# Reordering corrections, squared sums, edge copies and adding stores in a normalise-and-window kernel

## What was changed

The lists of steps are reordered. In `ROUND_BOTH`, `fix` goes right behind `window`, `ssq` behind the second `keep`, and GpSimd's adding store becomes a step of its own, `add`, which stands behind `edges`. Window, correction and squares of chunk 6 are put at the end of the round of chunk 3, and its other steps are spread over the last round. In the first part of `ROUND_LAST`, chunks 5 and 6 of image 0 no longer go tile by tile with six short logs and exponentials but as image 1's chunks do (`dens`, `nums`, `logs`, `ratio`, one log over three tiles), and `add` follows `edges`. In the rounds of image 1, `ssq`, `energy` and `edges` of chunk c+2 go ahead of `logs` of chunk c. Of the very last chunk, two denominators' own-channel products run ahead of the numerators of the chunk before, in banks of their own (`ahead`).

```diff
--- before.py
+++ after.py
@@ -181,6 +181,8 @@
     READS = ((0, 1, 2, 3, 4, 5, 6), (6, 5, 4, 0, 1, 2, 3))
     STAGED = (4, 5, 6)
     END = CHUNKS - 1
+    LAST = CHUNKS * B - 1
+    WIDE = END - 1
     EDGES, EDGE_N = edge_rows(C)
     LOWROW = P // 2
     EDGE_K = LOWROW + EDGE_N
@@ -515,6 +517,18 @@
         s_out = sem("last_out_written")
         s_last = sem("last_out_stored")
 
+        def den_bank(done, n):
+
+            if done == LAST:
+                return (ps_m[0], ps_p, ps_m[1])[n][:, 0:CPX]
+            return (ps_dens[:, n, :] if done >= WIDE else ps_den[(KT * done + n) % 2])[:, 0:CPX]
+
+        def logged(done, n):
+
+            if done < WIDE:
+                return KT * done + n
+            return KT * WIDE + done - WIDE + (n if done == LAST else min(n, 1))
+
         def wait(eng, s, value):
 
             if value > 0:
@@ -538,24 +552,24 @@
             "ssq:0 energy:0 project:0.1 keep:0.1 edges:0 low:0 square:1 fix:1 project:0.2 keep:0.2 ssq:1 energy:1 edge:0 "
             "edges:1 low:1 window:0@2 project:1.0 keep:1.0 project:1.1 keep:1.1 project:1.2 keep:1.2 window:1@2 edge:1",
         ) + tuple(
-            f"tile:{c}.0 tile:{c}.1 tile:{c}.2 window:{c + 2} square:{c + 2} quotient:{c}.0 quotient:{c}.1 quotient:{c}.2 "
-            f"project:{c + 2}.0 keep:{c + 2}.0 fix:{c + 2} ssq:{c + 2} project:{c + 2}.1 energy:{c + 2} keep:{c + 2}.1 "
-            f"edges:{c + 2} project:{c + 2}.2 keep:{c + 2}.2 "
-            + f"low:{c + 2} " + (f"window:{END} square:{END} " if c == END - 3 else "")
-            + f"window:{c + 2}@2 edge:{c + 2}" for c in range(END - 2)) + (
-            f"project:{END}.0 keep:{END}.0 fix:{END} ssq:{END} project:{END}.1 energy:{END} keep:{END}.1 edges:{END} "
-            f"project:{END}.2 keep:{END}.2",)
+            f"tile:{c}.0 tile:{c}.1 tile:{c}.2 window:{c + 2} fix:{c + 2} square:{c + 2} quotient:{c}.0 quotient:{c}.1 "
+            f"quotient:{c}.2 project:{c + 2}.0 keep:{c + 2}.0 project:{c + 2}.1 keep:{c + 2}.1 ssq:{c + 2} energy:{c + 2} "
+            f"edges:{c + 2} project:{c + 2}.2 keep:{c + 2}.2 add:{c} low:{c + 2} "
+            + (f"window:{c + 2}@2 edge:{c + 2}" if c < END - 3 else f"window:{END} fix:{END} square:{END}")
+            for c in range(END - 2)) + (
+            f"project:{END}.0 keep:{END}.0 energy:{END} project:{END}.1 keep:{END}.1 ssq:{END} window:{END - 1}@2 "
+            f"project:{END}.2 keep:{END}.2 edge:{END - 1} edges:{END}",)
 
         A, Z = END - 2, END - 1
         ROUND_LAST = (
             f"moments1 tile:{A}.0@1 quotient:{A}.0@1 tile:{A}.1@1 gather norm1 fix:0 square:0 quotient:{A}.1@1 "
-            f"tile:{A}.2@1 ssq:0 energy:0 edge:{END}@1 quotient:{A}.2@1 edges:0 tile:{Z}.0@1 square:1 fix:1 "
-            f"tile:{Z}.1@1 quotient:{Z}.0@1 window:{END} quotient:{Z}.1@1 tile:{Z}.2@1 edge:0 quotient:{Z}.2@1 ssq:1 "
-            f"energy:1 edges:1 tile:{END}.0@1 quotient:{END}.0@1 tile:{END}.1@1 quotient:{END}.1@1 tile:{END}.2@1 "
-            f"quotient:{END}.2@1 fix:2 square:2",
-        ) + tuple(f"dens:{c} nums:{c} logs:{c} energy:{c + 2} edge:{c + 1} ssq:{c + 2} edges:{c + 2} ratio:{c} "
+            f"tile:{A}.2@1 ssq:0 energy:0 edges:0 quotient:{A}.2@1 edge:{END}@1 add:{A}@1 dens:{Z}@1 nums:{Z}@1 square:1 "
+            f"logs:{Z}@1 fix:1 window:{END} ratio:{Z}@1 edge:0 ssq:1 energy:1 edges:1 add:{Z}@1 dens:{END}@1 nums:{END}@1 "
+            f"logs:{END}@1 ratio:{END}@1 add:{END}@1 fix:2 square:2",
+        ) + tuple(f"dens:{c} " + (f"ahead:{END} " if c == END - 1 else "")
+                  + f"nums:{c} ssq:{c + 2} energy:{c + 2} edges:{c + 2} logs:{c} edge:{c + 1} ratio:{c} add:{c} "
                   f"fix:{c + 3} square:{c + 3}" for c in range(CHUNKS))
-        BY_CHUNK = ("low", "square", "window", "fix", "ssq", "energy", "edges", "edge", "tile", "quotient", "dens", "nums", "logs", "ratio")
+        BY_CHUNK = ("add", "ahead", "low", "square", "window", "fix", "ssq", "energy", "edges", "edge", "tile", "quotient", "dens", "nums", "logs", "ratio")
 
         def items(words, i):
             for word in " ".join(words).split():
@@ -694,7 +708,7 @@
                 elif what == "edges":
 
                     copy_edges(sp, i, c, EDGES if i < B else EDGES[0::2], s_e)
-                elif what == "ratio" and c == CHUNKS - 1:
+                elif what == "ratio" and CHUNKS * (i - 1) + c == LAST:
 
                     for kt in range(KT):
                         sp.wait_ge(s_out, kt + 1)
@@ -745,20 +759,14 @@
                     pool.wait_ge(s_stc, 16 * len(STAGED))
                     for r in ratios:
                         clear_pads(r, s_rz)
-                elif what == "quotient" and n == KT - 1:
+                elif what == "edges" and i == B:
+
+                    copy_edges(pool, i, c, EDGES[1::2], s_ep)
+                elif what == "add" and CHUNKS * (i - 1) + c < LAST:
 
                     done = CHUNKS * (i - 1) + c
                     pool.wait_ge(s_rat, KT * (done + 1))
                     pool.wait_ge(s_st[c], 16 * i)
-                    pool.dma_start(out_v[i - 1, c], ratio(done), accum_op=ALU.add).then_inc(s_acc[done % len(ratios)], 16)
-                elif what == "edges" and i == B:
-
-                    copy_edges(pool, i, c, EDGES[1::2], s_ep)
-                elif what == "ratio" and c < CHUNKS - 1:
-
-                    done = CHUNKS * (i - 1) + c
-                    pool.wait_ge(s_st[c], 16 * i)
-                    pool.wait_ge(s_rat, GM + KT * (c + 1))
                     pool.dma_start(out_v[i - 1, c], ratio(done), accum_op=ALU.add).then_inc(s_acc[done % len(ratios)], 16)
                 elif what == "read" and i < 0:
 
@@ -925,7 +933,7 @@
                             act.wait_ge(s_rz, len(ratios) * 2)
                         wait(act, s_acc[done % len(ratios)], 16 * (done // len(ratios)))
                     r = ratio_tile(done, n)
-                    nc.scalar.activation(r, pixels(ps_den[m % 2][:, 0:CPX]), ACT.Ln, bias=tinyc[:, :],
+                    nc.scalar.activation(r, pixels(den_bank(done, n)), ACT.Ln, bias=tinyc[:, :],
                                          scale=float(WINDOW_W)).then_inc(s_ln, 1)
                     act.wait_ge(s_ln, m + 1)
                     nc.scalar.activation(r, r, ACT.Exp, scale=-1.0).then_inc(s_rec, 1)
@@ -934,20 +942,20 @@
 
                     done = CHUNKS * (i - 1) + c
                     act.wait_ge(s_acc[done % len(ratios)], 16 * (done // len(ratios)))
-                    if c == CHUNKS - 1:
+                    if done == LAST:
                         for n in range(KT):
                             r = ratio_tile(done, n)
                             act.wait_ge(s_den, KT * done + n + 1)
-                            nc.scalar.activation(r, pixels(ps_dens[:, n, 0:CPX]), ACT.Ln, bias=tinyc[:, :],
+                            nc.scalar.activation(r, pixels(den_bank(done, n)), ACT.Ln, bias=tinyc[:, :],
                                                  scale=float(WINDOW_W)).then_inc(s_ln, 1)
-                            act.wait_ge(s_ln, GM + c + n + 1)
+                            act.wait_ge(s_ln, logged(done, n + 1))
                             nc.scalar.activation(r, r, ACT.Exp, scale=-1.0).then_inc(s_rec, 1)
                         return
                     act.wait_ge(s_den, KT * (done + 1))
                     r = ratio_all(done)
                     nc.scalar.activation(r, all_pixels(ps_dens), ACT.Ln, bias=tinyc[:, :],
                                          scale=float(WINDOW_W)).then_inc(s_ln, 1)
-                    act.wait_ge(s_ln, GM + c + 1)
+                    act.wait_ge(s_ln, logged(done, KT))
                     nc.scalar.activation(r, r, ACT.Exp, scale=-1.0).then_inc(s_rec, 1)
 
             act.wait_ge(s_zero, 3)
@@ -1268,17 +1276,18 @@
                 elif what == "ratio":
 
                     done = CHUNKS * (i - 1) + c
-                    dve.wait_ge(s_num, KT * (done + 1 if c < CHUNKS - 1 else done))
-                    dve.wait_ge(s_rec, GM + c + (1 if c < CHUNKS - 1 else 0))
+                    if done < LAST:
+                        dve.wait_ge(s_num, KT * (done + 1))
+                        dve.wait_ge(s_rec, logged(done, KT))
                     for n in range(KT):
-                        if c == CHUNKS - 1:
+                        if done == LAST:
                             dve.wait_ge(s_num, KT * done + n + 1)
-                            dve.wait_ge(s_rec, GM + c + n + 1)
+                            dve.wait_ge(s_rec, logged(done, n + 1))
                         r = ratio_tile(done, n)
                         nc.vector.scalar_tensor_tensor(r, pixels(ps_num[n][:, 0:CPX]), TINY, r, ALU.add,
                                                        ALU.mult).then_inc(s_rat, 1)
-                        if c == CHUNKS - 1:
-                            dve.wait_ge(s_rat, GM + KT * c + n + 1)
+                        if done == LAST:
```

(44 more changed lines are left out.)

## The computation

```python
def _L1_conv_ref(x):                        # window of 5 along the width, of 20 along the channels
    s = box_sum(box_sum(x, 1, 1), 2, 5)
    num = box_sum(s * s, 3, 20)
    d = box_sum(box_sum(box_sum(x * x, 1, 1), 2, 5), 3, 20)
    norm = c0[:, None] * c1[None, :]        # how many rows and columns a window covers
    return jnp.nan_to_num(num / (d * norm[None, :, :, None]), nan=1.0)

# _gn: normalisation of each image over 32 groups of channels
x = x + _L0_conv_ref(_gn(x), ...)           # shifted and plain 1x1 products with gates: gives "x1"
x = x + _L1_conv_ref(_gn(x))                # x: (16, 56, 56, 384) float32
```

## The kernel as it stood

| what | us |
|---|---|
| time, median of 3 runs (lowest, highest) | 309.05 (307.19, 310.29) |
| the profiled execution's own time | 307.44 |
| span of its slowest core (cores: 301.0 to 305.6) | 305.6 |
| TensorE (PE) busy | 257.7 (84%) |
| VectorE (DVE) busy | 226.2 (74%) |
| ScalarE (ACT) busy | 198.5 (65%) |
| GpSimd (POOL) busy | 78.2 (26%) |

### Profiler output for the unedited kernel

One profiled execution on the slowest core, in us unless ns is written; L12 is line 12 of the kernel. 1 busy time (PEld: TensorE's weight loads), 2 busy tenths in 40 slices (PEclk: granted clock), 3 DMA queues, 4 the chain that ended last, 5 costly groups with the idle time before them and its releaser, 6 DMA issues.

```text
span 305.6 us, 4051 instructions; the slowest of 8 cores (301.0 to 305.6 us)
## 1 busy us (share of the span) xinstructions
PE 257.7 (84%) x1260; PEld 135.3 (44%) x1260; DVE 226.2 (74%) x445; ACT 198.5 (65%) x386; POOL 78.2 (26%) x133
## 2 busy tenths in 40 slices
PE   0087999899999999999999997987958678899960
PEld 0065566455555556645545443543523323444420
DVE  2668459558755836567989798989978869999760
ACT  3534243575656667559887768686677978999540
POOL 5934700033120316301232210411020214232210
PEclk9999559999999997999999999999997999999995
DMA  7999920557988163491347567266700639778793
GB/s 220 279 314 279 179 74 6 180 133 189 230 240 254 53 212 95 167 290 46 97 138 155 131 128 196 17 141 136 195 9 11 79 59 174 131 123 125 123 149 114
DMA packets 25138, 44.85 MB, mean 147 GB/s; under 512 B 5850, under 2 KB 19640, under 8 KB 25117
## 3 DMA queue, kind: packets, MB, share of 16 engines
q1 hardware_dynamic: 20109, 33.53, 37.8%
q0 software_dynamic: 5008, 11.07, 23.8%
HBM read 13.46 MB, written 19.45 MB: 108 GB/s over the span
## 4 chain that ended last, share of the span: by engine, by line
PE 29%; DVE 27%; issue 16%; DMA 11%; SPq 9%; ACT 5%; POOL 1%; DVEq 0%; ACTq 0%; POOLq 0%
PE ps_md L1434 21%; DVE sums L1230 7%; DMA stg<-in_xP 5%; SPq L643 4%; DMA edge<-sums 4%; DVE sums L1207 3%; DMA sh<-hl 2%; DVE hl L1230 2%; SPq L591 2%; PE ps_p L1377 2%; SPq L649 2%; DVE w L1266 1%; PE ps_md L1338 1%; DVE xin L1278 1%; DVE edge L1259 1%
## 5 line engine op out<-in xcount | busy, mean ns | idle before, releaser
L1434 PE MATMUL ps_md<-hl,w 128*128 128x448 f16 (+1 forms) x378 | 80.0, 356 | 1.4 <-DVE w L1165 1.4
L1434 PE MATMUL ps_md<-sh,w 128*128 128x448 f16 (+3 forms) x294 | 63.5, 355 | 2.0 <-ACT x L887 2.0
L591 POOL DMA_DIRECT2D sh<-hl x84 | 40.4, 492 | 90.3 <-PE ps_md L1434 74.9
L1434 PEld LDWEIGHTS ps_md<-hl,w 128*128 128x128 f16 x378 | 37.0, 99 | 38.0 <-DVE w L1165 2.7
L1434 PEld LDWEIGHTS ps_md<-sh,w 128*128 128x128 f16 (+1 forms) x294 | 28.5, 98 | 28.9 <-ACT x L887 2.6
L887 ACT ACTIVATE x<-ps_md,yb 128x448 f32<-128x448 f32 x42 | 26.4, 628 | 21.8 <-PE ps_md L1434 16.1
L1327 PE MATMUL ps_md<-sums,cst 128*128 128x448 f32 x60 | 27.6, 564 | 5.1 <-ACT stg L928 3.1
L1010 DVE BATCH_NORM_STATS2 st<-xin 128x6 f32<-128x448 f32 x27 | 15.1, 614 | 15.3 <-DMA xin<-in_xP 15.3
L1230 DVE TENSOR_TENSOR_SCAN sums<-xq 128x464 f32<-128x464 f32 x24 | 25.2, 1105 | 0.4 <-ACT xq L902 0.4
L892 ACT ACTIVATE squared<-x 128x448 bf16<-128x448 f32 x42 | 24.2, 577 | 1.3
L902 ACT ACTIVATE xq<-x,nb,rs 128x448 f32<-128x448 f32 x30 | 20.5, 747 | 0.0
(11 more groups left out here) (203 smaller groups left out, 448.6 us busy)
## 6 DMA issues: line engine op xcount, KB each, us to landing
out_xP<-x SPq DMA_DIRECT2D x13, 703.5 KB, 5.1
xin<-in_xP SPq DMA_DIRECT2D x9, 672.0 KB, 6.6
sh<-hl SPq DMA_DIRECT2D x84, 56.0 KB, 2.5
out_xP<-w POOLq DMA_DIRECT2D x5, 703.5 KB, 7.4
out_xP<-xin POOLq DMA_DIRECT2D x4, 703.5 KB, 7.3
out_xP<-stg POOLq DMA_DIRECT2D x4, 703.5 KB, 7.1
sums<-in_xP SPq DMA_DIRECT2D x4, 672.0 KB, 12.9
hl<-stg SPq DMA_DIRECT2D x3, 672.0 KB, 7.4
```

The costliest lines, as they stand in the source:

```text
L591: eng.dma_start(sh[row:row + EACH, SLOT[c], parts, 2:2 + CPX], hl[place:P:SHIFT_PERIOD, tiles, src_parts, a:a + CPX]).then_inc(ready[SLOT[ ...
L1434: last = nc.tensor.matmul(ps_m[m % 2][:, 0:CPX + e], w16[0:k_rows, i, f, wpart, n * P:(n + 1) * P], rhs, start=(t == 0), stop=(t == len(te ...
```

## Measured

New time over old: 1.0255, so slower.

The changed kernel takes 315.93 us (315.08 to 329.74) against 309.05 us before; the ratio is 1.0255, with a 95% interval of 1.0197 to 1.0313. It is slower by 2.5%, where 305.0 us was forecast.

The account below looks back on a forecast made before the run. TensorE and VectorE were taken as nearly full in the middle stage, VectorE as gapless in the last stage's steady part. Gains 0.8 + 1.2 + 3.0 = 5.0 us, less about 1, gave 309.05 - 4.0 = 305.0 us, range 301.5 to 308.8.

Parts of the forecast that it names:

- 0.8 us gained: Middle stage: the new order removes TensorE's 1.76 us gap; 0.2 us in each of four rounds, 0.8 us in all.
- wait for the copies stay: Middle stage: VectorE's work and its wait for the edge copies, 0.96 us in a round, were to remain unchanged.
- about 1 us for adds that now start close together and hold up a log through its buffer: Deduction from the 5.0 us of gains: closely spaced adding stores delay a log, costing about 1 us.
- The slower case that the forecast named: Last stage: adds of image 0's chunks 5 and 6 start a never-draining backlog; about 311 us; slower by over 1%: 0.09.
- 3.0 of 3.74 us: Between the stages: chunk 0's edge copies ahead of the add save 3.0 us of VectorE's 3.74 us idle.
- 1.37 us that the moments: Middle stage's end: ScalarE's last x1 writes come earlier, so 1.2 us of the moments' 1.37 us wait goes.
- ScalarE's new order gives nothing: Last stage's steady part: VectorE is busy without gaps, 6.6 us per chunk, so reordering ScalarE gains nothing.
- Two denominators put ahead in the last chunk: Last stage: they take about 1.6 us, delay chunk 5's numerators by a us, given back in the last chunk: 0.

## Afterwards

### Why the prediction was wrong

The main cause of the outcome, stated outright: the adding stores of 703.5 KB were moved behind the edge copies, where they run at the same time as these copies, and an add that has begun keeps them from the DMA engines until it is through. With the adds of both places issued early again, and all else of the change kept, the kernel took 0.9954 of the time before instead of 1.0255; with the adds moved alone in the old kernel it took 1.0175.

1. **In the middle stage, where image 1's first layer runs beside image 0's second, the forecast counted 0.8 us gained and let VectorE's "wait for the copies stay": this is the first step that failed.** The forecast priced the squared sums and corrections there and left the moved add out, so it put at nothing what cost most. The add of a chunk now starts with the edge copies of the chunk two further on. Two of VectorE's four waits rose from 0.9 and 0.8 us to 2.3 and 3.5 (medians of the cores; one fell, from 2.1 to 1.0), TensorE behind them idled up to 5.00 us, and its clock fell to 1.2 GHz for 3 to 7 us on all eight cores. The stage took 66.8 us instead of 63.8. With the adds put back there it took 62.5, and with the adds issued only when the copies had landed, 61.1. What the lower clock costs by itself was not separated from the waits.

2. **The forecast took off "about 1 us for adds that now start close together and hold up a log through its buffer": the mechanism was seen, its size and its victim were not.** GpSimd executes in order; it held the finished add of image 0's chunk 5 for 6.5 us, because the next edge copies, for which it had idled 9.29 us, stand ahead of it. So two adds started within 0.6 us and a third 6.3 us later. The log waited 0.44 us for its buffer. The edge copies of image 1's chunk 2 waited in full: VectorE lost 4.7 us (median) to them that were 0 before, and on six of the eight cores TensorE's clock fell to 1.2 GHz behind it. With that one add issued before those copies, the four steady chunks of image 1 took 27.2 us instead of 31.6: 4.4 us, not 1. The slower case that the forecast named (about 311 us, a backlog of adds that never drains) had the right cause for this stage, but the backlog drained after this one wait, and its loss came on top of the middle stage's.

3. **Between the stages the copies of chunk 0 go ahead of the add, for which the forecast counted 3.0 of 3.74 us: right in its mechanism, too large.** The wait is gone (median 3.3 us before, 0 after), and the stretch between the stages shrank from 21.2 to 18.9 us, by 2.3. With the adds moved alone in the old kernel, so without the one wide log and exponential over three tiles, it shrank by 3.3. In the changed kernel VectorE waits 0.81 us for the wide exponential of chunk 5, and TensorE runs the denominators at the lower clock level, six products in 4.08 us where 2.42 to 2.49 is usual (slowest core).

4. **Of the 1.37 us that the moments (the statistics' first step) wait at the stage's end, the forecast counted 1.2: the wait is gone, the time only in part.** VectorE goes straight from the edges into the moments. With the adds early, the middle stage took 62.7 us, 1.1 less than before, where 0.8 and 1.2 were counted; VectorE's work sets that stage, and it did not shrink. It even spread a little: the correction, put right behind the scan that it corrects, starts only when the scan has ended, and from the start of that scan to the start of the energy scan a round now takes 5.03 us instead of 4.88 on every core, which is about 0.5 us of the missing 0.9 over the stage.

5. **"ScalarE's new order gives nothing" in the last stage: it costs.** With squared sums ahead of each log, VectorE waits 0.2 us for each exponential. With the logs first again the four steady chunks took 26.4 us instead of 27.2, and the last stretch 16.5 instead of 17.3: 1.6 us together.

6. **Two denominators put ahead in the last chunk, counted as 0: nothing speaks against it, but it was not tested alone.** The last stretch took 17.3 us with the squared sums first and 16.5 with the logs first, 16.8 before.

So the gains were counted too large as well. With the adds of both places early, the stages of the trace come to 2.4 us less than before (1.1, 0.5 and 2.3 gained, 1.5 lost behind them), and the time fell by 1.1 us on that chip; the forecast's gains were 5.0 us.

The Trainium skill, page DMA: Bandwidth & Descriptors, section Queues, rings and completion order, says that each DMA engine takes turns between the queues that have work, and drains one whole packet, typically of 9 to 17 descriptors, before it switches. The trace fits this if the rows of 5.6 KB that the profile counts one by one are such descriptors: for 3 us all 97 of them recorded were of GpSimd's queue (93.0% of the engines' time) while copies of SyncE's queue stood issued, and in the 2.5 us behind the add 555 of 568 were of SyncE's. That the add, 128 rows or 8 for each of 16 engines, is one such turn on each engine is inferred; no run here changed the size of an add.

### What to carry to other kernels

A large DMA off the critical path has no cost only as long as nothing small and urgent starts while it runs (here some 7 us from issue to landing): before you move one, look in the timeline for what will be issued while it runs, and keep them apart either way, since for the middle stage earlier (62.5 us) and later still (61.1 us) both beat the overlap (66.8 us). Later still cost 1.8 us in the next stage, through what GpSimd then did late. On an engine that issues in order, a store placed behind a wait for other work is held by it, and two held stores leave together. When three engines are near full, a change of order on the second-busiest is not free: read how far ahead its result is of the engine that wants it (here an exponential that ended 2.6 us ahead of its quotient became one that VectorE waits 0.2 us for).

### What the runs showed of the hardware

An add of 703.5 KB, once begun, left the copies of another queue no share for several us: 0 of 97 packets in 3 us on the slowest core, and on each core a stretch of 2.6 to 4.1 us without one. The forecast had not counted on this.

TensorE's clock fell after idle stretches that the change brought in: 5.00 us of idling ahead of products at 2.79 us instead of 1.49. Between 150 and 290 us of the span the lower level took 13.7 us per core (median) after the change, and 3.4 us before; with the adds put back it was still 10.2 us, most of it in the stretch between the stages, and that kernel was faster than the one before. So the lower clock by itself is no proof of a longer kernel.

A VectorE operation on 6 elements a partition took 2.06 us instead of 0.17 beside GpSimd's clearing of a buffer, and on all eight cores such an operation ended within 0.1 us of the clearing. The Trainium skill, page GPSIMD Engine Reference, section Specifications, states that GpSimd shares its interfaces to SBUF with VectorE, with contention for VectorE's instructions that run in a 2-port mode or have two inputs in SBUF. The operation has one input, in SBUF, so the trace fits this if it ran in such a mode, which no view shows; its neighbour in the same stretch, which read PSUM, took its usual 0.17 us.
